# Feed-forward routing weights repeated over the partitions by transfers from DRAM, or by selecting products on TensorE

### Which function is being tuned?

```python
# _L0_ffn_ref
scores = softmax(xt @ gate_w.T)
idx = top_k(scores + gate_b, 2)[1]
cw = sum(one_hot(idx, E) * take_along_axis(scores, idx)[..., None], axis=1)
h1 = einsum('td,efd->etf', xt, w1) + b1[:, None, :]
h3 = einsum('td,efd->etf', xt, w3) + b3[:, None, :]
y = einsum('etf,edf->etd', swiglu(h1 * h3), w2) + b2[:, None, :]
out = einsum('te,etd->td', cw, y) + shared
# _L1_ffn_ref
topk_w, topk_idx = top_k(softmax(x @ gate_w.T), 4)
topk_w = topk_w / sum(topk_w)
# a token beyond the 128th of an expert gets the weight 0 there
out = sum_e(gate_e * (silu(x @ Wg[e]) * (x @ Wu[e])) @ Wd[e]) + shared
```

### What does the change do?

The combined weights `cw` are no longer cut into three bfloat16 parts: they are transposed in float32 on TensorE into PSUM, ScalarE writes half of them to `rows` (experts x 512), and SyncE stores them in a DRAM tensor of two slots and waits for it. From there a transfer repeats one row (2 KB) over 128 partitions (ffn1: two transfers, 64 partitions each) into a ring of SBUF tiles, 2 in ffn0 and 4 in ffn1; a slot is written again once VectorE has used it. The shared expert of ffn0 becomes the first group of a pass, with the factor 0.5 and no tile. `sel0` and `sel1` go, and with them 0.8 MB of the constants.

```diff
+def route_halve(k, act, s, p, rows):
+    act.wait_ge(s["r_turned"], p + 1)
+    if p >= 1:
+        act.wait_ge(s["r_kept"], 16 * p)
+    act.activation(rows[:], k.bank[7][0:rows.shape[0], :], ACT.Copy, scale=0.5).then_inc(s["r_rows"], 1)
+
+def route_keep(sp, s, p, rows, kept):
+    sp.wait_ge(s["r_rows"], p + 1)
+    sp.dma_start(kept[p % 2], rows[:]).then_inc(s["r_kept"], 16)
+    sp.wait_ge(s["r_kept"], 16 * (p + 1))
...
 # route_turn
-        ins = pe.transpose(turned[0:rows, j * P:(j + 1) * P], split[:, j, :], k.h("identb"))
+        ins = pe.transpose(k.bank[7][0:rows, j * P:(j + 1) * P], cw[:, j, :], k.c("ident"))
...
 # route_vector
-    if n == 5:
-        link(dve.tensor_copy(part(0), buf["cw"][:]))
-        link(dve.tensor_tensor(buf["rest"][:], buf["cw"][:], part(0), ALU.subtract))
-        link(dve.tensor_copy(part(1), buf["rest"][:]))
-        link(dve.tensor_tensor(buf["rest"][:], buf["rest"][:], part(1), ALU.subtract))
-        dve.tensor_copy(part(2), buf["rest"][:]).then_inc(s["r_split"], 1)
-    if n == 6:
-        dve.wait_ge(s["r_turned"], p + 1)
-        rows = 3 * W
-        dve.tensor_copy(buf["rows"][0:rows, p % 2, :], k.bank[7][:].bitcast(BF16)[0:rows, 0:T]) \
-            .then_inc(s["r_rows"], 1)
...
 # biased_ffn (ffn0)
+    expert = lambda n: E0 if n == 0 else n - 1
+    def spread_rows(sp, wide, p):
+        for e in range(E0):
+            c = p * E0 + e
+            if c >= WIDE:
+                ahead = c - WIDE
+                sp.wait_ge(s["act"], ahead // E0 * N + ahead % E0 + 2)
+            sp.dma_start(wide[:, c % WIDE, :], buf["kept"][p % 2, e].partition_broadcast(P)) \
+                .then_inc(s[f"cw{c % WIDE}"], 16)
...
+            for p in range(PASSES):
+                if p:
+                    sync(sp, p)
+                spread_rows(sp, wide, p)
...
-                pe.matmul(k.bank[CW[g % 2]][:], k.h("sel0")[0:3 * W, e * P:(e + 1) * P], buf["rows"][0:3 * W, p % 2, :],
-                          start=True, stop=True).then_inc(s["cw"], 1)
...
-                dve.tensor_tensor(a[:, g % 2, :], p1[:], k.bank[CW[g % 2]][:], ALU.mult).then_inc(s["act"], 1)
+                if g % N == 0:
+                    dve.tensor_scalar(a[:, g % 2, :], p1[:], 0.5, None, ALU.mult).then_inc(s["act"], 1)
+                else:
+                    c = g // N * E0 + g % N - 1
+                    dve.wait_ge(s[f"cw{c % WIDE}"], 16 * (c // WIDE + 1))
+                    dve.tensor_tensor(a[:, g % 2, :], p1[:], wide[:, c % WIDE, :], ALU.mult).then_inc(s["act"], 1)
...
 # capped_ffn (ffn1), WIDE = 4
+            for half in range(2):
+                sp.dma_start(wide[64 * half:64 * half + 64, c % WIDE, :],
+                             buf["kept"][p % 2, 2 * n - 2 + half].partition_broadcast(64)).then_inc(s[f"cw{c % WIDE}"], 16)
...
-                pe.matmul(k.bank[CW[c % 2]][:], k.h("sel1")[0:3 * E1, (n - 1) * P:n * P],
-                          buf["rows"][0:3 * E1, p % 2, :], start=True, stop=True).then_inc(s["cw"], 1)
...
-                    dve.tensor_tensor(a[:, g % (LAG + 1), :], o, k.bank[CW[c % 2]][:], ALU.mult).then_inc(s["act"], 1)
+                    dve.wait_ge(s[f"cw{c % WIDE}"], 32 * (c // WIDE + 1))
+                    dve.tensor_tensor(a[:, g % (LAG + 1), :], o, wide[:, c % WIDE, :], ALU.mult).then_inc(s["act"], 1)
```

More of the change, by code:

```diff
@@ L46, in tables @@
                     ("seg0", NT * E0), ("seg1", NT * E1)])
-    half = layout([("sel0", (E0 + 1) * P), ("sel1", (E1 // 2) * P), ("pick", 16 * P), ("lower", P), ("ones", P), ("hide", P),
+    half = layout([("pick", 16 * P), ("lower", P), ("ones", P), ("hide", P),
                    ("identb", P)])
@@ L354, in cut_vector @@
         .then_inc(s["x_low"], 1)
-ROUTE = ["logits", "r_diff", "r_exp", "r_mask", "r_count", "r_split", "r_turned", "r_rows"]
+ROUTE = ["logits", "r_diff", "r_exp", "r_mask", "r_count", "r_cw", "r_turned", "r_rows", "r_kept"]
 def route_logits(k, pe, s, p, g, experts):
@@ L378, in route_counts, with route_turn @@
     ins.then_inc(s["r_count"], 1)
[L381 to L385, removed]
+def route_turn(k, pe, s, p, cw):
+    pe.wait_ge(s["r_cw"], p + 1)
+    rows = cw.shape[2]
     for j in range(NT):
-        ins = pe.transpose(turned[0:rows, j * P:(j + 1) * P], split[:, j, :], k.h("identb"))
+        ins = pe.transpose(k.bank[7][0:rows, j * P:(j + 1) * P], cw[:, j, :], k.c("ident"))
     ins.then_inc(s["r_turned"], 1)
+def route_halve(k, act, s, p, rows):
[7 more added lines that the diff above has]
+    sp.wait_ge(s["r_kept"], 16 * (p + 1))
 def route_exp(act, s, p, buf):
@@ L436, in route_vector @@
             dve.tensor_copy(buf["mask"][:], buf["over"][:]).then_inc(s["r_mask"], 1)
-        link(dve.tensor_tensor(cw, buf["score"][:], buf["over"][:], ALU.mult))
-        if cap:
+        if p >= 1:
+            dve.wait_ge(s["r_turned"], p)
+        ins = dve.tensor_tensor(cw, buf["score"][:], buf["over"][:], ALU.mult)
+        if not cap:
+            ins.then_inc(s["r_cw"], 1)
+        else:
+            link(ins)
             link(dve.tensor_reduce(buf["sum"][:], cw, AX_X, ALU.add))
@@ L441, in route_vector, with route_buffers @@
             link(dve.tensor_tensor(cw, cw, spread(buf["sum"][:], full, 2), ALU.mult))
[L442 to L448, removed]
-    if n == 5:
-        link(dve.tensor_copy(part(0), buf["cw"][:]))
-        link(dve.tensor_tensor(buf["rest"][:], buf["cw"][:], part(0), ALU.subtract))
-        link(dve.tensor_copy(part(1), buf["rest"][:]))
-        link(dve.tensor_tensor(buf["rest"][:], buf["rest"][:], part(1), ALU.subtract))
-        dve.tensor_copy(part(2), buf["rest"][:]).then_inc(s["r_split"], 1)
-    if n == 6:
-        dve.wait_ge(s["r_turned"], p + 1)
-        rows = 3 * W
-        dve.tensor_copy(buf["rows"][0:rows, p % 2, :], k.bank[7][:].bitcast(BF16)[0:rows, 0:T]) \
-            .then_inc(s["r_rows"], 1)
-def route_buffers(sb, experts, width, base):
+    if n == 4 and cap:
+        dve.wait_ge(s["r_count"], p + 1)
+        link(dve.tensor_tensor(buf["rank"][:], logits, spread(buf["base"], full, 1), ALU.add))
+        link(dve.tensor_scalar(buf["rank"][:], buf["rank"][:], float(CAP), None, ALU.is_le))
+        link(dve.tensor_tensor(buf["base"], buf["base"], k.bank[7][:, NT * E:(NT + 1) * E], ALU.add))
+        dve.tensor_tensor(cw, cw, buf["rank"][:], ALU.mult).then_inc(s["r_cw"], 1)
+def route_buffers(k, sb, number, experts, width, base):
     full = [P, NT, experts]
@@ L466, in route_buffers @@
     buf["top"], buf["sum"] = sb("r_top", [P, NT]), sb("r_sum", [P, NT])
-    buf["cw"], buf["rest"] = sb("r_cw", [P, NT, width]), sb("r_rest", [P, NT, width])
-    buf["split"] = sb("r_split", [P, NT, 3 * width], BF16)
-    buf["rows"] = sb("r_rows", [P, 2, T], BF16)
+    buf["cw"] = sb("r_cw", [P, NT, width])
+    buf["rows"] = sb("r_rows", [experts, T])
+    buf["kept"] = k.nc.dram_tensor(f"r_kept_{number}", (2, experts, T), F32, kind="Internal").ap()
     buf["mask"] = sb("r_mask", full, BF16)
@@ L589, in _ @@
             k.zero_stale(sp, s)
+            if nxt.sync:
+                nxt.sync(sp, 0)
         @block.tensor
@@ L703, in biased_ffn @@
     G, N, W = 1, E0 + 1, E0 + 1
-    CW = (4, 6)
+    WIDE = 2
     ALL = PASSES * N
-    s = k.semaphores("ffn0", ["dve", "h", "cw", "h1", "h3", "gate", "linear", "tanh", "act", "down",
-                              "cw_turned", "cw_rows", "summed", "done"] + PREP + ROUTE)
+    s = k.semaphores("ffn0", ["dve", "h", "cw0", "cw1", "h1", "h3", "gate", "linear", "tanh", "act", "down",
+                              "cw_rows", "summed", "done"] + PREP + ROUTE)
     w = lambda name: k.w(G, name)
@@ L710, in biased_ffn, with taken, sync @@
     home, sb = k.room(number)
-    buf = route_buffers(sb, E0, W, None)
+    buf = route_buffers(k, sb, number, E0, W, None)
+    expert = lambda n: E0 if n == 0 else n - 1
     cwr = sb("ffn0_cwr", [P, 2, T])
     x_high, x_low = sb("ffn0_x_high", [P, 2, T], F32R), sb("ffn0_x_low", [P, 2, T], F32R)
+    def taken(pe, count):
+        pe.wait_ge(s["r_rows"], count)
+        pe.wait_ge(s["cw_rows"], count)
+    def spread_rows(sp, wide, p):
[6 more added lines that the diff above has]
+                .then_inc(s[f"cw{c % WIDE}"], 16)
+    def sync(sp, p):
+        route_keep(sp, s, p, buf["rows"], buf["kept"])
     def tensor(pe, p, n):
@@ L722, in tensor @@
             if p >= 1:
-                pe.wait_ge(s["cw_rows"], p)
+                taken(pe, p)
             prepare_tensor(k, pe, s, p, 0)
@@ L729, in tensor @@
         if n == 7:
[L730 to L735, removed]
+            route_turn(k, pe, s, p, buf["cw"])
     def scalar(act, p, n):
@@ L747, in scalar @@
         if n == 8:
-            act.wait_ge(s["cw_turned"], p + 1)
+            route_halve(k, act, s, p, buf["rows"])
             act.activation(cwr[0:W, p % 2, :], k.bank[7][0:W, :], ACT.Copy).then_inc(s["cw_rows"], 1)
@@ L764, in vector @@
             cut_vector(k, dve, s, p, x_high, x_low)
```

(87 more changed lines are left out.)

12 lines of the change are left out of this document (removed).

### What did one profiled run look like?

The page is one execution under the profiler, slowest core; times in us unless marked ns, Lnnn a source line. Parts: engine busy times, 40 slices in busy tenths (PEclk is TensorE's granted clock), DMA queues, the critical chain, the costliest instruction groups (busy, mean ns, idle before and its releaser), DMA issues. The chain is left out here.

```text
span 1926.4 us, 23846 instructions
## 1 busy us (share of the span) xinstructions
PE 1773.1 (92%) x7613; PEld 938.9 (49%) x7613; DVE 1467.3 (76%) x2421; ACT 902.1 (47%) x2115; POOL 752.5 (39%) x850
## 2 busy tenths in 40 slices
PE   6879999999999799989998999988898988889999
PEld 2346654555555466646665555533332333335555
DVE  5868865655555488857777788789999999988886
ACT  3335544555546355435565333455465554333332
POOL 4832222334333223332210000068989899770000
PEclk9989999999999899979999999999999999899999
DMA  6000000000000000010000000000000000000000
GB/s 257 1 1 1 1 0 1 1 1 1 1 1 1 1 1 1 1 44 1 2 2 1 1 1 1 1 17 6 12 1 17 1 11 6 1 1 1 1 6 17
DMA packets 9787, 20.20 MB, mean 10 GB/s; under 512 B 1088, under 2 KB 8384, under 8 KB 8768
## 3 DMA queue, kind: packets, MB, share of 16 engines
q1 hardware_dynamic: 9664, 18.68, 2.8%
HBM read 14.48 MB, written 1.05 MB: 8 GB/s over the span
## 5 line engine op out<-in xcount | busy, mean ns | idle before, releaser
L2103 POOL TENSOR_TENSOR ssm_hc<-ssm_h,ssm_cm 128x512 f32<-128x512 f32 x256 | 324.5, 1288 | 47.3 <-DVE ssm_h L2157 46.1
L307 PE MATMUL banks<-ffn_x_high,up_high 128*128 128x512 f32 x544 | 282.2, 519 | 10.2 <-ACT ffn_s1g L857 6.2
L2042 PE MATMUL banks<-ssm_hc,const 128*128 128x512 f32 x512 | 269.1, 608 | 0.2
L2157 DVE TENSOR_TENSOR_SCAN ssm_h<-banks,ssm_dbx 128x512 f32<-128x512 f32 x208 | 248.0, 1207 | 5.3 <-issue 3.3
L2087 ACT ACTIVATE banks<-banks,a_neg 128x510 f32<-128x510 f32 x256 | 167.1, 659 | 171.4 <-PE banks L2018 170.0
L309 PE MATMUL banks<-ffn_x_high,up_low 128*128 128x512 f32 x544 | 216.1, 397 | 0.0
L308 PE MATMUL banks<-ffn_x_low,up_high 128*128 128x512 f32 x544 | 215.9, 397 | 0.0
L1504 POOL TENSOR_SCALAR wide_pin<-wide_pin,wide_rden 128x256 f32<-128x256 f32 x256 | 117.6, 478 | 223.0 <-DVE wide_rden L1522 223.0
L343 POOL TENSOR_TENSOR x_norm<-x_centred,x_square 128x512 f32<-128x512 f32 x32 | 41.5, 1297 | 392.9 <-ACT x_square L338 392.9
L1739 ACT ACTIVATE ffn_th<-banks 128x512 f32<-128x512 f32 (+1 forms) x136 | 81.2, 597 | 213.7 <-PE banks L309 191.6
L307 PEld LDWEIGHTS banks<-ffn_x_high,up_high 128*128 128x128 f32 x544 | 102.7, 189 | 98.8 <-issue 43.9
(11 more groups left out here) (228 smaller groups left out, 3518.1 us busy)
## 6 DMA issues: line engine op xcount, KB each, us to landing
ssm_packed<-ssm_parts SPq DMA_DIRECT2D x48, 64.0 KB, 2.0
up_whole<-in_up SPq DMA_DIRECT2D x1, 2304.0 KB, 14.9
weights<-in_weights SPq DMA_DIRECT2D x1, 2048.0 KB, 23.2
up_whole<-in_up SPq DMA_DIRECT2D x1, 2048.0 KB, 7.9
half<-in_half SPq DMA_DIRECT2D x1, 1440.0 KB, 17.9
weights<-in_weights SPq DMA_DIRECT2D x1, 1168.0 KB, 25.4
weights<-in_weights SPq DMA_DIRECT2D x1, 1152.0 KB, 7.9
const<-in_const SPq DMA_DIRECT2D x1, 1042.0 KB, 9.9
```

Source lines behind the costliest of these rows:

```text
L307: pe.matmul(out, w_high, x_high, start=True, stop=False)
L2042: pe.matmul(k.bank[5][:], k.c("hot")[:, P - row:2 * P - row], hc[:, i % LAG, :], start=False, stop=(i % NP == NP - 1)).then_inc(s["red"], 1)
L2103: pool.tensor_tensor(hc[:, i % LAG, :], h[:, i % HOLD, :], cm[:, i // NP % 2, :], ALU.mult) \
L2157: dve.tensor_tensor_scan(h[:, n % HOLD, :], k.bank[DELTA[n % AHEAD]][:], product, 0.0, ALU.mult, ALU.add).then_inc(s["h"], 1)
```

### How fast was the old version?

| | |
|---|---|
| median of 3 runs | 1930.89 us |
| profiled execution | 1928.22 us, its span 1926.4 us, mean granted TensorE clock 0.977 |
| TensorE busy | 1773.1 us (92%) |
| VectorE busy | 1467.3 us (76%) |
| ScalarE busy | 902.1 us (47%) |
| GpSimd busy | 752.5 us (39%) |
| L307 to L309, up products, x544 each | 282.2, 215.9 and 216.1 us |
| L1704 and L824, down products, x272 and x144 | 139.3 and 82.7 us |
| L1695, selecting product of ffn1, x128 | 49.7 us, 388 ns each |
| L816, selecting product of ffn0, x72 | 27.7 us, 385 ns each |
| L1793 and L924, product with the routing weights (VectorE), x128 and x72 | 679 and 677 ns each |
| DMA | 20.20 MB, mean 10 GB/s |

### Did it help?

Change in run time: -1.6%.

| | kernel before | changed kernel |
|---|---|---|
| first comparison, median | 1931.09 us (1929.56 to 1931.49) | 1899.12 us (1898.00 to 1900.31) |
| ratio, 95% interval | | 0.9841 (0.9829 to 0.9852) |
| profiled execution, its span | 1928.22 us, 1926.4 us | 1898.00 us, 1896.2 us |
| mean granted TensorE clock in the profile | 0.977 | 0.970 |
| TensorE busy, VectorE busy | 1773.1, 1467.3 us | 1727.3, 1455.0 us |

The change saves 32 us. On chip 2 the same changed kernel took 1890.02 us against 1928.45 (0.9797, 0.9778 to 0.9817), 38 us less.

The account below looks back on a forecast made before the run. TensorE was taken to pace the four feed-forward stages, VectorE close behind. Of 53 us at most, 19 us (biased), 21 us (capped) and 2 us (loads, transposes) made 42 us saved with transfers hidden: 1889 us, range 1872 to 1911.

Parts of the forecast that it names:

- the split of the sum: Feed-forward stages: 19 us from biased and 21 us from capped selecting products, 2 us from shorter loads and fewer transposes: 42 us.
- The step that failed: Feed-forward stages: 75% of the gain from removed selecting products counted, 19 us biased and 21 us capped, for waits between engines.
- The price per product: TensorE, per selecting product: 0.22 us capped (128, 28 us), about 0.35 us biased (72, 25 us), 53 us at most.
- The term that was sized too small: Feed-forward stages: shorter loads and fewer transposes save 2 us.
- just where it is the limit: VectorE, where routing runs: it loses five splitting steps and one copy per pass, near 1.7 us.
- The transfers hide: Ring transfers: 256 KB lands in 3 us; rings of two and four leave about 8 and over 9 us.
- the way to a slower kernel: Row read 128 times lands in over 10 us, biased groups wait about 2 us, near 2000 us; slower overall: 0.06.

### Why the prediction came out as it did

The change saves 32 to 38 us for two reasons of about the same size, and the prediction of 42 us (1889 us, range 1872 to 1911) put nearly all of it on one. The time lies in the range, but the split of the sum was wrong, so that it came close is in part luck. Below, biased stages are those of the first kind of expert layer (8 experts) and capped ones those of the second (32); a middle pass is one of 512 tokens that also carries the routing of the pass after it.

- **Main cause, first half: VectorE's five splitting steps are gone.** They stood between the routing weights and TensorE's transposes of them, and TensorE, which works in order, waited there: it was idle for 17.4 us before these transposes in the kernel before. With dummy products put back in the changed kernel, so that TensorE is freed of not a single product and only the rest of the change is left, this wait was 4.3 us, 13 us less, and the kernel took 1913.7 us against 1927.8: 14 us gained. A middle pass gained 1.5 us (biased) and 0.9 us (capped) that way. With the splitting steps put back alone, the wait was 25.2 us in place of the 9.1 of the changed kernel, and the time 1916.6 us in place of 1890.0. Of these 26.5 us, 5.4 lie in the attention stage rot, where TensorE had half its clock for some 17 us in that trace; at the same mean granted clock of 0.976 the difference is 20 us.
- **Second half: the 200 selecting products.** Left out of the kernel before, they gave 14 us (1913.3 us). Left out beside the rest of the change they gave 24 us (1913.7 against 1890.0 on another chip), or 21 against 1893.1, the time on the same chip of the changed kernel without its later transfers. TensorE's price of them is about 50 us (72 of 0.35 and 128 of 0.20), and about half of it came back as waiting: its idle time ahead of the up products rose from 10.5 to 31.8 us when the dummy products went, and ahead of the transposes from 4.3 to 9.1 us.
- **How the halves add up.** In a biased middle pass at full clock they simply do: 1.1 us for the products alone, 1.5 us for the rest alone, 2.6 us for both. In a capped one it is 1.0 and 0.9 us, and 2.3 us for both. The whole times, 14 and 14 us against 38, do not. With only the products gone, three of the four middle biased passes had a fall of the clock and took 43.7 us, no less than before, and rot took 223.5 us against 220.0. Whether such falls make up all of the missing 10 us is not shown.
- **The step that failed** is "I count 75% of the biased gain (19 us) and 75% of the capped gain (21 us)", 40 us for the products. The price per product was read rightly: 0.22 us in the capped stage (measured 0.20 in the mean of the pass that hosts no routing, 0.24 by one step), and about 0.35 us in the biased one (TensorE's busy time of a middle pass is 41.95 us with nine dummy products and 38.77 us without, 0.35 for each; 0.41 by one step). But a middle pass got shorter by only 1.1 and 1.4 us when these products went, of 3.2 and 3.1 us of TensorE time; the two biased stages together became 10 us shorter and the two capped ones 12 us. Where the next pass is routed, VectorE sets the pace (in a capped stretch it is busy for 19.17 us of 20 and TensorE for 17.90, in a biased one for 3.69 of 4 and TensorE for 2.37), so a product is worth a third to a half of its price in a middle pass, and the whole of it only where no routing is hosted.
- **The term that was sized too small** is the rest: 2 us for shorter loads and fewer transposes. It is 14 us and more, and most of it is the splitting. The prediction saw the 1.7 us a pass that VectorE loses "just where it is the limit" and then gave them no time of their own; for TensorE's wait of 17.4 us at the transposes it had no term. One error covered the other.
- **The transfers hide**, as predicted. The estimate was 3 us for 256 KB, and they land in 3.0 us; without all later ones the middle passes take the same 40.9 and 46.0 us. So the way to a slower kernel, a row that takes over 10 us to land, did not occur.
- **32 or 38 us** goes mostly with the clock. The two traces of the changed kernel are 8.1 us apart, and 5.1 us of it lie in rot: 225.5 us in the first, with TensorE at 1.2 GHz near its end, and 220.4 in the second. The same kernel took 1898.0 to 1900.3 us at a mean granted clock of 0.968 to 0.970 and 1890 us at 0.976. The chip alone does not decide it: without the later transfers it took 1890.4 us at 0.977 and 1898.1 us at 0.968 on one chip. What does decide it stays open. The Trainium skill, "TensorE: Matmul & The Clock Gate", section "What's actually happening", says that the window of the clock gate runs freely and does not start anew with a kernel; that the fall at the end of rot lasts for about 16 us in one trace of a program and for a short time in the other agrees with it, and does not prove it.

### What carries over to other kernels?

Where two engines take turns in setting the pace, the busy time that leaves one of them is worth its price only in the stretches that this one bounds; count those stretches, and multiply by them and not by one factor for all. Then look for short operations of the other engine that stand ahead of something the first must take in order: five steps of 0.2 to 0.3 us in each pass were here worth as much as 200 matmuls. To find the shares, put back each part alone as work that nobody reads, and compare passes at full clock as well as whole times. When adding up waits, count one engine's records alone: the weight load and the matmul of one transpose each show the same wait (23.5 and 17.4 us in the kernel before).

### What did the runs show of the hardware?

VectorE and GpSimd slow each other when both work from SBUF. In the changed kernel the last product of a biased group reads two SBUF tiles, where it read one and a PSUM bank before. GpSimd's clamp of `ffn_hl` that starts while this product runs takes 952 ns in the mean (48 of them), and took 614 ns in the kernel before (57). The longer clamp then meets the first product of `ffn_p`, which takes 921 ns where it starts within the clamp (30) and 686 ns elsewhere (42); over all its mean rose from 688 to 784 ns. The mean of the last product itself rose from 677 to 712 ns. The timeline (start us, duration us), of the changed kernel and then of the kernel before:

```profile
179.88 0.69 DVE L929 SCALAR_TENSOR_TENSOR ffn_p<-ffn_th,ffn_hg 128x512 f32<-128x512 f32 x1
...
184.60 0.94 POOL L899 TENSOR_SCALAR ffn_hl<-ffn_hl 128x512 f32<-128x512 f32 x1
...
185.09 0.98 DVE L929 SCALAR_TENSOR_TENSOR ffn_p<-ffn_th,ffn_hg 128x512 f32<-128x512 f32 x1
...
188.16 0.68 DVE L941 TENSOR_TENSOR ffn_a<-ffn_p,ffn_wide 128x512 f32<-128x512 f32 x1
...
188.36 0.95 POOL L899 TENSOR_SCALAR ffn_hl<-ffn_hl 128x512 f32<-128x512 f32 x1
```

```profile
186.26 0.68 DVE L924 TENSOR_TENSOR ffn_a<-ffn_p,banks 128x512 f32<-128x512 f32 x1
...
186.54 0.61 POOL L886 TENSOR_SCALAR ffn_hl<-ffn_hl 128x512 f32<-128x512 f32 x1
```

Alone the first product takes 0.69 us, started within the clamp 0.98; the clamp takes 0.61 us beside a last product with a PSUM operand and 0.95 beside one with two SBUF operands, which itself stays at 0.68. The Trainium skill, "SBUF — State Buffer", section "SBUF: two separate sides", says that an instruction of VectorE with two SBUF inputs and one of GpSimd that reads SBUF share one port pair as an exclusive lock, so the later one waits; these rows agree in that the one that starts later has the record that is longer by some 0.3 us. The same section says that DMA does not contend with the engines' ports. The passes of equal length with and without 52 to 93 GB/s of transfers agree.

In the changed kernel a mean granted clock that is lower by 0.001 went with about 1.2 us more (1899.5 - 1890.0 over 0.976 - 0.968); with the splitting steps put back it was 0.8 us (1917.9 - 1910.4 over 0.976 - 0.967, on one chip). A comparison of two variants by a few microseconds needs both clocks beside the times.
